# Attention chunks scheduled one at a time instead of in pairs

### What is the reference?

```python
q = x @ w_dq.T @ w_uq.T
kv = x @ w_dkv.T @ w_ukv.T
k, v = jnp.split(kv, 2, axis=-1)
...
attn = jnp.einsum('bhqd,bhkd->bhqk', q, k) * SCALE
attn = attn + mask
attn = jax.nn.softmax(attn.astype(jnp.float32), axis=-1)
out = jnp.einsum('bhqk,bhkd->bhqd', attn, v)
...
x = x + attn_out @ w_out.T + ffn(xn)
```

### What does the change do?

The loop over pairs becomes a loop over single chunks. Before the sums of chunk j it issues the scores of chunk j+1, unless j+1 is the first chunk of the second batch row; those scores are issued after the boundary. The number of instructions of each kind stays as it was, and so do the buffers.

```diff
             emit_scores(0)
-            emit_scores(1)
-            for jb in range(0, NKC, 2):
-                j0, j1 = jb, jb + 1
-                half = 0 if j0 < nA else 1
-                pvm = 0
-                for j in (j0, j1):
-                    mp = (j - (nA - 4)) if j < nA else (j - 32)
-                    if 0 <= mp < 4:
-                        nmask += 1
-                        pb = (j - jlo) % 2
-                        wt(V, "mS", exp_sm[j])
-                        inc(V.tensor_tensor(out=ptile[:, pb, 0, :], in0=ptile[:, pb, 0, :],
-                                            in1=masksb[:, mp, :], op=ALU.mult), V)
-                        pvm = inc(V.tensor_tensor(out=ptile[:, pb, 1, :], in0=ptile[:, pb, 1, :],
-                                                  in1=masksb[:, mp, :], op=ALU.mult), V)
-                wt(T, "mS", exp_sm[j1])
-                if pvm:
+            for j in range(NKC):
+                half = 0 if j < nA else 1
+                pb = (j - jlo) % 2
+                if j + 1 < NKC and j + 1 != nA:
+                    emit_scores(j + 1)
...
+                use_mask = 0 <= mp < 4
+                if use_mask:
+                    nmask += 1
+                    wt(V, "mS", exp_sm[j])
+                    inc(V.tensor_tensor(out=ptile[:, pb, 0, :], in0=ptile[:, pb, 0, :],
+                                        in1=masksb[:, mp, :], op=ALU.mult), V)
+                    pvm = inc(V.tensor_tensor(out=ptile[:, pb, 1, :], in0=ptile[:, pb, 1, :],
+                                              in1=masksb[:, mp, :], op=ALU.mult), V)
                     wt(T, "mV", pvm)
-                if fin_vm and j0 == nA:
+                else:
+                    wt(T, "mS", exp_sm[j])
+                if fin_vm and j == nA:
                     wt(T, "mV", fin_vm)
-                for j in (j0, j1):
...
-                    post_tm[j] = inc(mm, T)
-                if jb + 2 < NKC:
-                    emit_scores(jb + 2)
-                    emit_scores(jb + 3)
-                if j1 == half_last[half]:
+                st = (j == half_first[half])
+                sp_ = (j == half_last[half])
...
+                post_tm[j] = inc(mm, T)
+                if sp_:
                     fin_vm = boundary(half)
                     nb += 1
+                    if j + 1 < NKC and j + 1 == nA:
+                        emit_scores(j + 1)
```

More of the change, by code:

```diff
@@ L618, in emit_attn_sweep @@
             emit_scores(0)
-            emit_scores(1)
-            for jb in range(0, NKC, 2):
-                j0, j1 = jb, jb + 1
-                half = 0 if j0 < nA else 1
-                pvm = 0
-                for j in (j0, j1):
-                    mp = (j - (nA - 4)) if j < nA else (j - 32)
-                    if 0 <= mp < 4:
-                        nmask += 1
-                        pb = (j - jlo) % 2
-                        wt(V, "mS", exp_sm[j])
-                        inc(V.tensor_tensor(out=ptile[:, pb, 0, :], in0=ptile[:, pb, 0, :],
-                                            in1=masksb[:, mp, :], op=ALU.mult), V)
-                        pvm = inc(V.tensor_tensor(out=ptile[:, pb, 1, :], in0=ptile[:, pb, 1, :],
-                                                  in1=masksb[:, mp, :], op=ALU.mult), V)
-                wt(T, "mS", exp_sm[j1])
-                if pvm:
+            for j in range(NKC):
[3 more added lines that the diff above has]
+                    emit_scores(j + 1)
+                if half == 0:
+                    mp = j - (nA - 4)
+                else:
+                    mp = j - 32
+                use_mask = 0 <= mp < 4
[6 more added lines that the diff above has]
+                                              in1=masksb[:, mp, :], op=ALU.mult), V)
@@ L651, in emit_attn_sweep @@
-                if jb + 2 < NKC:
-                    emit_scores(jb + 2)
-                    emit_scores(jb + 3)
-                if j1 == half_last[half]:
+                st = (j == half_first[half])
+                sp_ = (j == half_last[half])
+                for hh in range(HPG):
+                    T.matmul(out=(psb6 if hh == 0 else psb7)[0:64, :],
+                             lhsT=onesb[:, 0:64], rhs=ptile[:, pb, hh, :],
+                             start=st, stop=sp_)
+                for hh in range(HPG):
+                    mm = T.matmul(out=bank(hh), lhsT=vg[:, j - jlo, hh * 128:(hh + 1) * 128],
+                                  rhs=ptile[:, pb, hh, :], start=st, stop=sp_)
```

### Where does the old version spend its time?

The page is one execution under the profiler, slowest core; times in us unless marked ns, Lnnn a source line. Parts: engine busy times, 40 slices in busy tenths (PEclk is TensorE's granted clock), DMA queues, the critical chain, the costliest instruction groups (busy, mean ns, idle before and its releaser), DMA issues.

```text
span 5788.2 us, 44340 instructions; the slowest of 8 cores (5702.9 to 5788.2 us)
## 1 busy us (share of the span) xinstructions
PE 3555.3 (61%) x12909; PEld 1268.6 (22%) x13124; DVE 2323.3 (40%) x3070; ACT 902.0 (16%) x918; POOL 155.1 (3%) x245
## 2 busy tenths in 40 slices
PE   2443422676555656465656464768888888439993
PEld 1111111222010101010111111223333333224442
DVE  3444444225040404041423231265555553566552
ACT  3333342231201011111111110000000000220001
POOL 0000000010000000000000000000000000000000
PEclk9655655896555656565665656789999999659996
DMA  4323213684020202020202011365555552335544
GB/s 138 106 102 117 95 51 118 210 274 154 2 95 2 95 2 95 2 95 10 87 22 75 30 53 42 102 214 149 148 147 148 151 146 101 131 120 156 146 139 145
DMA packets 344786, 610.07 MB, mean 105 GB/s; under 512 B 10530, under 2 KB 228130, under 8 KB 306978
## 3 DMA queue, kind: packets, MB, share of 16 engines
q1 hardware_dynamic: 303634, 348.74, 19.8%
q0 software_dynamic: 40720, 255.87, 13.6%
HBM read 554.24 MB, written 50.33 MB: 104 GB/s over the span
## 4 chain that ended last, share of the span: by engine, by line
PE 49%; DVE 18%; issue 14%; ACT 9%; DMA 6%; another core or an unknown queue 1%; DVEq 1%; PEldq 1%; ACTq 0%; SPq 0%; POOL 0%; POOLq 0%
PE psp L1027 6%; PE psb L644 5%; PE psb L648 5%; PE psp L709 4%; ACT ptile L614 4%; PE psb L887 4%; PE psp L887 3%; DVE accTw L404 3%; PE psb L903 3%; PE psp L607 3%; PE psp L903 3%; ACT xntb L340 2%; DVE hqfm L973 1%; DMA pe<-wuT 1%; PE psb L435 1%
## 5 line engine op out<-in xcount | busy, mean ns | idle before, releaser
L644 PE MATMUL psb<-ptile,onesb 128*64 128x512 bf16 x576 | 295.5, 617 | 283.8 <-ACT ptile L614 157.8
L1027 PE MATMUL psp<-hqfm,tdq 128*128 128x512 bf16 x2007 | 451.6, 380 | 27.7 <-PE psp L1027 17.6
L614 ACT ACTIVATE ptile<-psp 128x1024 bf16<-128x1024 f32 x288 | 295.0, 1024 | 894.7 <-PE psp L607 879.3
L630 DVE TENSOR_TENSOR ptile<-ptile,masksb 128x512 bf16<-128x512 bf16 x64 | 27.3, 426 | 992.1 <-ACT ptile L614 992.1
L357 PE MATMUL psp<-identb,xntb 128*128 128x128 bf16 x352 | 93.4, 265 | 489.5 <-ACT xntb L340 290.2
L709 PE MATMUL psp<-wukv,ckv 128*128 128x256 bf16 x1152 | 287.4, 402 | 103.2 <-PE psp L709 67.9
L694 PE MATMUL psp<-ckv,wukv 128*128 128x512 bf16 x568 | 163.4, 411 | 301.4 <-issue 248.1
L887 PE MATMUL psp<-tgq,xqfm 128*128 128x512 bf16 x1004 | 299.0, 405 | 63.9 <-DVE hstg L870 53.1
L887 PE MATMUL psb<-tgq,xqfm 128*128 128x512 bf16 x1003 | 296.2, 409 | 56.7 <-DVE hstg L870 33.0
L903 PE MATMUL psb<-tuq,xqfm 128*128 128x512 bf16 x1005 | 270.2, 379 | 29.1 <-ACT hg L893 16.2
L607 PE MATMUL psp<-qfm,kg 128*128 128x512 bf16 x552 | 226.7, 499 | 93.8 <-PE psp L607 36.9
(11 more groups left out here) (158 smaller groups left out, 4073.4 us busy)
## 6 DMA issues: line engine op xcount, KB each, us to landing
xt<-wdT POOLq DMA_DIRECT2D x64, 1024.0 KB, 5.2
gsq<-wgT SPq DMA_DIRECT2D x64, 1024.0 KB, 12.3
usq<-wuT SPq DMA_DIRECT2D x64, 1024.0 KB, 10.9
dslab<-wdT SPq DMA_DIRECT2D x128, 512.0 KB, 3.9
xt<-wuT POOLq DMA_DIRECT2D x40, 1024.0 KB, 5.2
pa<-wgT POOLq DMA_DIRECT2D x36, 1024.0 KB, 6.1
xt<-xk SPq DMA_DIRECT2D x36, 1024.0 KB, 6.1
hs<-hstg POOLq DMA_DIRECT2D x16, 2048.0 KB, 14.0
```

The costliest lines, as they stand in the source:

```text
L614: a = S.activation(out=ptile[:, pb, :, :].rearrange("p h c -> p (h c)"), in_=bank2(sp), func=AF.Exp, scale=SCALE, bias=EXPB)
L644: T.matmul(out=(psb6 if hh == 0 else psb7)[0:64, :], lhsT=onesb[:, 0:64], rhs=ptile[:, pb, hh, :], start=st, stop=sp_)
L1027: mm = T.matmul(out=bank(bp + nh), lhsT=tdq[:, hcc, :], rhs=hqfm[:, hcc, nh * 512:(nh + 1) * 512], start=(hcc == 0), stop=(hcc == 63))
```

### How fast was the old version?

| | before |
|---|---|
| time, median of 3 runs | 5789.76 us (5772.5 to 5836.53) |
| time of the profiled execution | 5789.76 us |
| its span, slowest core (core 0) | 5788.2 us |
| spans of the eight cores | 5702.9 to 5788.2 us |
| TensorE busy | 3555.3 us, 61% |
| VectorE busy | 2323.3 us, 40% |
| ScalarE busy | 902.0 us, 16% |
| mean granted TensorE clock of core 0, whole span | 0.716 |
| mean granted clock of core 0, 1687 to 1852 us (a sweep) | 0.58 |

### What was predicted before the run?

TensorE was taken as bound by waits for exponentials and masks in eight attention sweeps, its matmuls mostly at 1.2 GHz. Savings of 354 + 145 = 499 us, less perhaps 40, left about 450: 5340 us, range 5250 to 5560.

### Faster or slower?

The edit saved 5.4% of the run time.

| | before | after |
|---|---|---|
| median of 12 runs each | 5833.03 us | 5509.95 us |
| range | 5772.5 to 5934.69 us | 5448.51 to 5614.96 us |
| ratio after / before, 95% interval | | 0.9455 (0.9407 to 0.9503) |
| profiled execution | 5789.76 us | 5455.21 us |
| span of its slowest core | 5788.2 us (core 0) | 5453.7 us (core 3) |

The kernel became faster by 5.5%, 323 us by the medians. Some executions of every kernel here run some per cent longer, at a lower granted clock on one die or both: the ratios leave them out and the medians do not, and of the two times of the last experiment 5265.09 us is such a one.

The account below looks back on a forecast made before the run.

Parts of the forecast that it names:

- 450 us forecast: Attention sweeps: 354 us from unmasked pairs and 145 us from masked ones, together 499, less perhaps 40 for slow matmuls.
- the 5600 us that were given for a clock that stays at the lower level: Attention sweeps: if the clock stays low, only the stalls go, 248 us less gaps and boundary.
- The stall lies on the path, and scores formed ahead take it off: Attention sweeps: TensorE's waits of 157.8 us for exponentials and 90.6 us for masks should go, leaving gaps of 0.26 us.
- the exponential and about the two mask products would be covered: Attention sweeps: a chunk's 2.24 us on TensorE covers an exponential, and about covers the two mask products too.
- A chunk of 2.24 us: Attention sweeps: one chunk takes 1.39 us of sums and 0.59 + 0.26 us of scores; a pair 4.48 us.
- So I expect 2.4 GHz for most of the sweep: Attention sweeps: mixed sums and scores raise TensorE's clock, as core 3 went from 1.00 to 0.59 us per score pair.
- the 40 us for slow matmuls after each boundary and start: Sweep starts and boundaries: matmuls still slow there give back perhaps 40 us of the 499 us gain.
- The middle boundary: even, as counted: Middle boundary of a sweep: scores now following it no longer hold up its reciprocals, so no net gain or loss.

Follow-up runs that it names:

- the last experiment: The changed kernel, but in the sweeps TensorE does not wait for its own scores and sums; 5144.8 and 5265.09 us in two runs.

### Why was the prediction right, and where its sum was too large?

The forecast was 5340 us, in a range of 5250 to 5560 us; the time is 5509.95 us. Direction, range and main mechanism were right; of 450 us forecast, 323 came. The time lies between the forecast and the 5600 us that were given for a clock that stays at the lower level.

**Main cause.** TensorE no longer stands between two chunks until ScalarE's exponential and VectorE's masks are done, because it forms the next scores in that time. On the mean of six cores, standing fell by 240 us, and 66 us of new short gaps came, since TensorE waits for its own scores and sums after each chunk: 174 us net. The sweep's matmuls, the same in number, got 114 us shorter, as part of them now runs at 2.4 instead of 1.2 GHz. With the scores of the next chunk put back behind the sums, but the work still done by single chunks, the kernel took 5905.57 us, against 5771.02 us before; so the order of scores and sums is the cause, not the smaller step. Scores ahead of the sums with the work still in pairs were not run.

**The stall lies on the path, and scores formed ahead take it off: right.** On core 3 the waits for the exponential fell from 171.3 to 9.7 us and for the masks from 82.8 to 16.6 us. That the exponential and about the two mask products would be covered held too: of 64 masked chunks 26 still waited, the longest 1.0 us.

**A chunk of 2.24 us: right at the upper level.** It takes 2.24 us there, and 3.52 us at the lower one.

**"So I expect 2.4 GHz for most of the sweep": the step that failed.** It rested on rows of core 3 of the kernel before, in which one pair of scores took 1.00 us and the next 0.59 us amid sums and scores. That rise did not last; between the rows that were read, the sums were back at the lower level:

```profile
1434.54 0.59 PE L644 MATMUL psb<-ptile,onesb 128*64 128x512 bf16 x2 [1.70 <-ACT ptile L614]
1435.07 0.87 PE L648 MATMUL psb<-ptile,vg 128*128 128x512 bf16 x2
1436.09 1.03 PE L644 MATMUL psb<-ptile,onesb 128*64 128x512 bf16 x2
```

With the change the clock, once up, did not fall again within any half sweep, but it often rose late: it was at 1.2 GHz for 55% of the sweep time over the eight cores and for 71% on core 3, the slowest. There a chunk took (723.4 + 133.7 + 26.3) / 288 = 3.07 us on average (busy, own gaps, standing), between the 2.24 us of the upper and the 3.52 us of the lower level. The first half sweep of that core ran at 0.50 for 50 us, a chunk every 3.52 us, though TensorE never stood longer than 0.29 us between chunks.

In the sum, the term that was too small is the 40 us for slow matmuls after each boundary and start. With it the sweeps were to take 288 x 2.24 + 40 = 685 us; on the mean of six cores they took 672 + 137 + 30 = 839 us, 154 us more. With sixteen extra matmuls ahead of each half sweep the clock rose within them and stayed up; the sweeps, without the 81.3 us of extra matmuls, then took 528.8 + 134.3 + 17.6 = 681 us on core 4, and the kernel 5345.55 us, a ratio of 0.9282 to before (the forecast was 0.922). Without TensorE's waits for its own work the clock rose in the second chunk after the boundary in the half sweep that was read, and the kernel took 5144.8 and 5265.09 us in two runs. So the gaps of 0.26 us are the reason: small as they are, a half sweep that starts at the lower level stays there for long or to its end. In 97 of the 112 half sweeps of eight chunks or more the clock was still at 0.50 after 10 us with the gaps, and in none without them.

**How much is clock, how much is stall.** The forecast gave about 190 us to the stall (its 5600 us with the clock staying low) and the other 260 us to the clock; 174 and 114 us came. So the stall was sized about right and the clock was not. The two can be had apart: the kernel before, with three extra matmuls put into its stall, so that TensorE stood no shorter but was busy, took 5541.77 us, 3.9% less than before, with its sweep matmuls down from 814.6 to 586.3 us on core 7. Neither effect replaces the other: with extra matmuls in both, so that the clock is mostly up, the new order takes 5345.55 us and the old one 5541.77 us.

The Trainium skill, in "TensorE: Matmul & The Clock Gate", section "What's actually happening", says that "the default state is throttled, and activity releases the throttle". The traces agree: on core 4 of the kernel with the extra matmuls the granted clock was 0.50 from 1485 to 1496 us, ahead of the sixteen extra matmuls, and 1.00 from 1502 us on, behind them. The same page, section "A second HAM failure mode: psum-queue depth-cycling", tells of a kernel whose short idles between groups of matmuls made the clock swing between its two levels; the kernel before does the same, as the three lines above show with stalls of 1.70 us, and the changed kernel does not: with gaps of 0.26 us alone its clock stayed low or, once up, stayed up.

**The middle boundary: even, as counted.** From the end of the first half's last sums to the second half's first ones, in the first group of core 3, it took 1492.65 - (1475.31 + 1.03) = 16.31 us before and 1487.40 - (1470.93 + 0.71) = 15.76 us after, both with two chunks' scores in it. Over the eight groups and six cores the mean went from 17.0 to 16.0 us.

### What carries over to other kernels?

Where TensorE waits for another engine once per step, form the next step's scores ahead of this step's sums; the wait then hides behind work that is there anyway. Before counting on it, read the granted clock of the whole stretch, since a rise that a few rows show may be undone some us later: a matmul stage that starts at 1.2 GHz may stay there with gaps as short as 0.26 us, and its steps must then be costed at that level. Waits of TensorE for its own results, where nothing needs them, cost their gap and here the clock as well.

### What did the runs show of the hardware that was not expected?

The same order of instructions with the same gaps ran at either level for tens of us: 0.50 from 1425 to 1450 us and 1.00 from 1750 to 1775 us on one core of the changed kernel. How soon a half sweep came to 1.00 depended on how it started: after sixteen matmuls in a row it was there. Once up, the clock could outlast longer stalls, but not reliably: with 1.32 us of standing in every chunk of 1752.54 - 1749.24 = 3.30 us, core 1 of the kernel with the scores put back ran at 1.00 from 1750 to 1800 us, and at 0.50 from 1825 to 1850 us. Within the 128 half sweeps of the eight cores the clock fell 550 times in the kernel before, 107 times in that one, and never in the changed kernel; with the change, then, it rose late but no longer fell. Extra matmuls that do nothing made the kernel before 3.9% faster. Why some half sweeps rise from the lower level by themselves, and others do not, stays open.
